# The deep part, the second attention and the last feed-forward joined into one program block, with the attentions' constants made inside the parts ahead

### What is the reference?

```python
x = x + _L0_attn_ref(_layernorm(x, axis=-1), ...)   # mamba
x = x + _L0_ffn_ref(_layernorm(x, axis=-1), ...)    # experts, top 2 of 8
x = x + _L1_attn_ref(_layernorm(x, axis=-1), ...)   # linear attention
x = x + _L1_ffn_ref(_layernorm(x, axis=-1), ...)    # experts, top 2 of 8
x = x + _L2_attn_ref(_layernorm(x, axis=-1), ...)   # softmax attention, distance decay: "decay"
x = x + _L2_ffn_ref(_layernorm(x, axis=-1), ...)    # eight three-layer nets, gated: "deep"
x = x + _L3_attn_ref(_layernorm(x, axis=-1), ...)   # rotary, 64-wide causal window: "window"
x = x + _L3_ffn_ref(_layernorm(x, axis=-1), ...)    # gated 128 to 512, two 512x512 layers, back to 128: "f3"
```

### Which lines change?

The constants of an attention (zeroed operands, constant columns, masks, scaled weights) become generators that the part ahead steps through: the second expert part makes those of the decay attention, the deep part those of the window attention. Their weights are loaded there too. Zeroing that ScalarE and GpSimd did is VectorE's now. The deep part, the window attention and the last feed-forward share one block. The window attention's first norm sweep is taken between the deep part's last additions; three of four norm chunks of the last feed-forward and two of its pairs of products are placed in the window attention's last steps, and its weights load once the deep part is over. In both attentions VectorE splits the first two tiles (and in the window rotates them) with buffers of their own, and GpSimd the rest. The early ScalarE operation with Silu goes. The residual copy with its bias moves from VectorE to GpSimd.

```diff
+def experts(k, r, early, first):
...
+                if early:
+                    early.load(sp)
...
+                masks = early.masks(pool) if early else iter(())
+                columns = early.columns(pool) if early else iter(())
                 for i in range(NT):
+                    if 2 <= i < NT - NB:
+                        next(masks, None)
+                    if i >= NT - NY:
+                        next(columns, None)
                     pool.wait_ge(s_yw, i + 1)
                     index = xg[:, i % NB, P:P + 1].bitcast(U32)
                     nc.gpsimd.indirect_dma_start(answers, bass.IndirectOffsetOnAxis(index, 0), yw[:, i % NY, :], None)\
...
+                zeros = early.zeros(v) if early else iter(())
                 for i in range(-2, NT + 1):
...
+                    if i >= 0:
+                        next(zeros, None)
...
+            window.load(sp)
...
+            pool.wait_ge(window.s_zero, 1)
+            for _ in window.masks(pool):
+                pass
+            for _ in window.columns(pool):
+                pass
...
+            zeros = window.zeros(v_)
+            for q in range(units + 1):
+                next(zeros, None)
+                if q < units:
+                    weigh(q)
+                if q:
+                    add_up(q - 1)
...
+                xt = k.X[:, c * CT:(c + 1) * CT, :]
+                v_.tensor_tensor(xt, bank[1 + c][:].rearrange("p (i d) -> p i d", i=CT), xt, ALU.add).then_inc(s_x, 1)
+                after_add(dve, c, s_x)
...
+    def zeros(self, e):
+
+        for a in [self.mp] + self.qp + self.kp:
+            e.memset(a[:], 0.0)
+            yield
+        for r in range(self.RV):
+            e.memset(self.V[:, r], 0.0)
+            yield
+        for r in range(self.R):
+            for half in (slice(0, 4), slice(4, 8)):
+                last = e.memset(self.kT[:, r, half], 0.0)
+                if half.start == 0 or r < self.R - 1:
+                    yield
+        if not self.windowed:
+            last = e.memset(self.norm2max[:], 0.0)
+        last.then_inc(self.s_zero, 1)
+        yield
...
+    def ready(self, engine):
+
+        engine.wait_ge(self.s_fixed, 1)
+        engine.wait_ge(self.s_mask, self.MASKS[self.windowed])
+        engine.wait_ge(self.s_scaled, 1)
...
+        def tensor(pe):
+            m.ready(pe)
+            norm.turn(pe, 0, bank[7])
+            for y in range(EARLY):
+                qkv(pe, y)
+            turn_q(pe, 0)
+            turn_k(pe, 0)
+            turn_q(pe, 1)
+            for y in range(FIRST, T + 2):
...
+        def rotate(engine, e, y):
+
+            engine.wait_ge(s_raw, y + 1)
+            if y > OWN:
+                engine.wait_ge(s_hi, y)
+            done, n = (s_rot_v, 2 * y) if y < OWN else (s_rot_p, 2 * (y - OWN))
+            mine, to = rot[who(y)], turned[who(y)][:].rearrange("p a h (d e) -> p e (a h) d", e=2)
+            pairs = raw[:, y % 2, 0:2 * P].rearrange("p (h d e) -> p h d e", d=HD // 2, e=2)
+            for i, (x, a) in enumerate(((0, 0), (1, 1), (1, 0), (0, 1))):
+                f = cs[:, y, a, None, :].to_broadcast([P, 2 * HEADS, HD // 2])
+                last = e.tensor_tensor(mine[:, i], pairs[:, :, :, x], f, ALU.mult)
+            last.then_inc(done, 1)
+            engine.wait_ge(done, n + 1)
+            e.tensor_tensor(to[:, 0], mine[:, 0], mine[:, 1], ALU.subtract)
+            e.tensor_tensor(to[:, 1], mine[:, 2], mine[:, 3], ALU.add).then_inc(done, 1)
+            engine.wait_ge(done, n + 2)
+
+        def split(engine, e, y):
+            engine.wait_ge(s_hi, y + 1)
+            done, n = (s_sp_v, y) if y < OWN else (s_sp_p, y - OWN)
+            split_in_parts(k, engine, n, qk_of(y), qp[y % 2], kp[y % 2], left[who(y)], done, first=False, e=e)
+
+        def vector_head(dve, c, added=None):
+
+            if c == 1:
+                wait(dve, added, 1 if added else 0)
+                norm.stats(dve, 0)
+            if c == C - 1:
+                norm.rows(dve, 0)
+                wait(dve, added, C if added else 0)
+                norm.stats(dve, 1)
+
+        def vector(dve):
+            v = nc.vector
+            if not windowed:
+                for c in range(C):
+                    vector_head(dve, c)
+            m.ready(dve)
+            for y in range(OWN):
                 if windowed:
+                    rotate(dve, v, y)
...
+            for y in range(OWN):
+                split(dve, v, y)
...
+            norm.rows(dve, 1)
...
+        def gpsimd(pool):
+            norm.power(pool, 0)
+            norm.power(pool, 1)
+            m.ready(pool)
+            for y in range(OWN, T):
+                if windowed:
+                    rotate(pool, nc.gpsimd, y)
+                split(pool, nc.gpsimd, y)
+                if y == 4 and not windowed:
+                    nc.gpsimd.tensor_tensor(X0[:], k.X[:], bo[:, None, :].to_broadcast([P, T, P]), ALU.add)\
+                        .then_inc(s_x0, 1)
...
+    TURNS = {(15, 2): 0, (15, 5): 1, (16, 0): 2}
+    STATS = {(14, 0): 0, (14, 3): 1, (14, 6): 2}
+    ROWS = {(15, 0): 0, (15, 3): 1, (15, 6): 2}
+    TAKES = {(15, 3): 0, (15, 6): 1, (16, 0): 2}
+    PAIRS = {(16, 2): 0, (16, 4): 1}
+    LATE = 4
+
+    def tensor_step(self, pe, y, w):
+        if (y, w) in self.TURNS:
+            self.norm.turn(pe, self.TURNS[y, w], self.k.bank[6])
+        if (y, w) in self.PAIRS:
+            self.pair(pe, self.PAIRS[y, w])
+
+    def scalar_step(self, act, y, w):
+        if (y, w) in self.TAKES:
+            self.norm.take(act, self.TAKES[y, w], self.k.bank[6])
+
+    def vector_step(self, dve, y, w):
+        if (y, w) in self.STATS:
+            dve.wait_ge(self.added, (self.STATS[y, w] + 1) * CT)
+            self.norm.stats(dve, self.STATS[y, w])
+        if (y, w) in self.ROWS:
+            self.norm.rows(dve, self.ROWS[y, w])
...
+                                           op1=ALU.mult).then_inc(self.s_a, 1)
+                    if n == 0:
+                        dve.wait_ge(self.added, k.T)
+                        self.norm.stats(dve, C - 1)
+                    if n == 1:
+                        self.norm.rows(dve, C - 1)
...
+        window = Mixer(k, "window", windowed=True)
+        k.part_sems += window.sems
+        deep_norm, window_norm = Norm(k, ((0,), (1,), (2,), (3,))), Norm(k, ((0,), (1, 2, 3)))
+        last = LastFeedForward(k, Norm(k, ((0,), (1,), (2,), (3,))), out)
+        with window.tmp, softmax_mixer(k, window, window_norm, last) as (w, head):
+            with deep(k, deep_norm, window) as (d, done):
+                pass
+            with ExitStack() as tmp:
+                last.allocate(done, tmp)
+                with nc.Block() as block:
+                    @block.sync
+                    def _(sp):
+                        d.sync(sp)
...
+                        d.tensor(pe)
+                        w.tensor(pe)
+                        last.tensor(pe)
...
+                        d.vector(dve, head)
+                        w.vector(dve)
+                        last.vector(dve)
```

More of the change, by code:

```diff
@@ L1695, in linear, with deep @@
         k.end_norm()
-def deep(k):
+@contextmanager
+def deep(k, norm, window):
     nc, t, C, T, E = k.nc, k.t, k.C, k.T, k.E
-    L0, bank = k.L, k.bank
+    L0, bank = norm.L0, k.bank
     RING, PROBS, COMB, START = 12, 8, 11, 12
@@ new lines, in gpsimd @@
+        def gpsimd(pool):
+            g = nc.gpsimd
+            for c in range(C):
+                norm.power(pool, c)
+            g.memset(sel[:], 0.0).then_inc(s_sel, 1)
+            g.memset(v3[:], 0.0)
+            g.memset(both[:], 0.0).then_inc(s_z, 1)
+            for part in range(3):
+                pool.wait_ge(s_sel, part + 1)
+                g.affine_select(out=sel[:], in_=sel[:], compare_op=ALU.not_equal, fill=1.0, base=-E * part,
+                                pattern=[[-1, E], [0, P]], channel_multiplier=1).then_inc(s_sel, 1)
+            pool.wait_ge(window.s_zero, 1)
[3 more added lines that the diff above has]
+                pass
@@ new lines, in turn_q, with turn_k, turn_maxima @@
+        def turn_q(pe, y):
+            if y >= EARLY - 1:
+                wait(pe, s_raw, min(y + 2, T))
+            wait(pe, s_qT, y)
+            turn(pe, y, qp, 6, s_tq)
+        def turn_k(pe, y):
+            wait(pe, s_q2, y - 2)
+            turn(pe, y, kp, 5, s_tk)
+        def turn_maxima(pe, y):
+            pe.wait_ge(s_mp, 5 * y + 5)
+            pe.wait_ge(s_kT, 2 * min(y + 3, T))
+            for g in range(G):
+                last = nc.tensor.transpose(bf16_bank(5)[:, g * P:(g + 1) * P],
+                                           mp[:, 2 * g:2 * g + 2].rearrange("p h s d -> p (h s d)"), k.identb[:])
+            last.then_inc(s_mt, 1)
@@ new lines, in masked, with first_pass @@
+        def masked(out):
+            dst = out[:, 0:2 * HW].rearrange("p (j q) -> p j q", j=2)[:, :, HW - MW:HW]
```

(207 more changed lines are left out.)

1559 lines of the change are left out of this document (686 added, 873 removed).

### What does the profiler show before the change?

How to read it: one execution, slowest core, us unless ns; L and a number is a source line. 1 busy time by engine, 2 the same in 40 slices (tenths; PEclk the granted TensorE clock), 3 DMA queues, 4 the chain that set the end, 5 groups by cost and what they waited for, 6 DMA issues and landing times. The chain is left out here.

```text
span 1441.8 us, 25141 instructions
## 1 busy us (share of the span) xinstructions
PE 1115.3 (77%) x8340; PEld 716.9 (50%) x8349; DVE 888.5 (62%) x2941; ACT 695.1 (48%) x1263; POOL 560.6 (39%) x716
## 2 busy tenths in 40 slices
PE   8886777778198362499827999859964999879998
PEld 3322222236188352499815777624322677644545
DVE  3599889986456555355478888544664778750100
ACT  2785456644044211122246888627644888632221
POOL 6288879863634316333443222020016655100000
PEclk9899999999589765699959999969985999989999
DMA  2996000001422206111120000020000000020000
GB/s 59 181 214 109 0 0 1 0 1 41 154 62 57 88 1 214 47 46 47 31 71 2 3 2 2 2 46 0 1 10 0 2 3 3 3 83 1 15 0 15
DMA packets 80455, 58.31 MB, mean 40 GB/s; under 512 B 14043, under 2 KB 69221, under 8 KB 80326
## 3 DMA queue, kind: packets, MB, share of 16 engines
q1 hardware_dynamic: 74630, 45.20, 13.9%
q0 software_dynamic: 4544, 9.38, 1.9%
q10 hardware_dynamic: 1152, 2.10, 0.4%
HBM read 28.13 MB, written 28.52 MB: 39 GB/s over the span
## 5 line engine op out<-in xcount | busy, mean ns | idle before, releaser
L654 PE MATMUL bank<-hC,ident 128*128 128x512 f32 x256 | 135.4, 654 | 48.8 <-POOL hC L939 46.8
L939 POOL TENSOR_TENSOR hC<-h,Cs 128x1024 f32<-128x1024 f32 x64 | 150.6, 2353 | 50.1 <-DVE h L838 49.9
L838 DVE TENSOR_TENSOR_SCAN h<-bank,state,dBx 128x512 f32<-128x512 f32 x128 | 157.3, 1270 | 3.5 <-POOL dBx L932 1.5
L1314 POOL DMA_INDIRECT moe_answers<-moe_yw,moe_xg x78 | 83.1, 1066 | 139.9 <-DVE moe_yw L1491 82.1
L2339 DVE CUSTOM_DVE_ANT_0 decay_below<-bank,decay_q_mask 128x256 bf16<-128x256 f32 x256 | 97.5, 419 | 19.9 <-PE bank L2152 19.2
L2339 DVE CUSTOM_DVE_ANT_0 window_below<-bank,window_q_mask 128x192 bf16<-128x192 f32 x256 | 80.5, 353 | 40.3 <-PE bank L2152 38.5
L654 PEld LDWEIGHTS bank<-hC,ident 128*128 128x128 f32 x256 | 47.3, 202 | 112.3 <-POOL hC L939 71.4
L751 ACT ACTIVATE bank<-dt,A 128x512 f32<-128x512 f32 x128 | 83.2, 683 | 28.4 <-DVE h L838 27.2
L2279 ACT ACTIVATE decay_pb<-bank 128x512 f32<-128x512 f32 x128 | 76.2, 598 | 34.0 <-PE bank L2167 33.4
L1385 PE MATMUL bank<-moe_xgT,moe_wac 128*128 128x128 f32 x624 | 87.1, 285 | 6.5 <-issue 4.1
L1400 PE MATMUL bank<-moe_wd,moe_hT 128*128 x624 | 83.1, 278 | 5.5 <-DVE moe_hT L1478 2.6
(11 more groups left out here) (465 smaller groups left out, 2845.9 us busy)
## 6 DMA issues: line engine op xcount, KB each, us to landing
moe_slots<-blank SPq DMA_DIRECT2D x16, 1040.0 KB, 15.9
moe_xg<-moe_slots SPq DMA_DIRECT2D x78, 65.0 KB, 1.8
moe_wa<-in_moe_w SPq DMA_DIRECT2D x2, 2048.0 KB
moe_back<-moe_answers SPq DMA_DIRECT2D x8, 256.0 KB, 5.4
moe_back<-moe_answers ACTq DMA_DIRECT2D x8, 256.0 KB, 6.0
moe_wu<-in_moe_wu SPq DMA_DIRECT2D x1, 2048.0 KB
deep_w<-in_deep_w SPq DMA_DIRECT2D x3, 512.0 KB, 5.1
moe_answers<-moe_yw,moe_xg POOLq DMA_INDIRECT x78
```

The lines of the kernel that those rows point to most:

```text
L654: last = nc.tensor.matmul(sum_bank(hh)[:], k.ident[:], hC[:, u % 2, hh, :], start=(n == 0), stop=(n == NS - 1))
L838: v.tensor_tensor_scan(h[:, u % 2, hh, :], decay_bank(u, hh)[:], dBx[:, u % 2, hh, :], state[:, n, hh:hh + 1], ALU.mult, ALU.add).then_inc ...
L939: g.tensor_tensor(hC[:, u % 2], h[:, u % 2], Cs[:, u % 2, None, :].to_broadcast([P, H, CW]), ALU.mult).then_inc(q_hC, 1)
L1314: nc.gpsimd.indirect_dma_start(answers, bass.IndirectOffsetOnAxis(index, 0), yw[:, i % NY, :], None)\
```

### What were the times without the change?

| what | value |
|---|---|
| median of 3 runs | 1440.54 us (1438.91 to 1444.34) |
| profiled execution, its own time | 1443.5 us |
| its span | 1441.8 us |
| busy in the span: PE / DVE / ACT / POOL | 77% / 62% / 48% / 39% |
| mean granted TensorE clock | 0.892 of full speed |

### What happened to the run time?

The edit saved 2.3% of the run time.

| | before | after |
|---|---|---|
| median | 1439.72 us (1438.55 to 1444.34, 4 runs) | 1408.53 us (1406.22 to 1409.71, 4 runs) |
| profiled execution, its own time | 1443.5 us | 1409.14 us |
| its span | 1441.8 us | 1407.4 us |
| mean granted TensorE clock | 0.892 | 0.901 |

The ratio of after to before is 0.9774, with a 95% interval of 0.9758 to 0.9789: 31.2 us less.

The account below looks back on a forecast made before the run. The prediction took three serial heads, through which TensorE mostly waits, as where the change acts. Its terms, -8 - 13 - 11 + 5 = -27, took 1440.5 to 1413.5 us; predicted 1414 us, range 1402 to 1428.

Parts of the forecast that it names:

- three heads: Starts of the last attention and feed-forward parts, where TensorE mostly waits; the change was to shorten them by 8, 13 and 11 us.
- The decay attention's head, predicted -8: First zeroing of keys to first maximum pass: 26.9 us to become 19, as zeroing and masks leave.
- The window attention's head, predicted -13: Deep part's last additions to first maximum: 31.5 us to become 18.5; constants leave, norm starts earlier, VectorE takes two tiles.
- The last feed-forward's head, predicted -11: First instruction to first hidden layer: 23.0 us to become about 12; norm chunks, weights and pairs move into the attention's tail.
- The 22 memsets in the deep part, predicted +4: Deep part: some 22 memsets of 0.48 us, two more per step, overrun VectorE and stall TensorE: +4 us.
- The same memsets in the expert part, predicted +1: Expert part: the same memsets placed on VectorE there cost +1 us.
- The strongest case against: Memsets and norm pieces stall TensorE in full stretches, some 35 us against 32: 1444 us; slower by over 0.5%: chance 0.02.

### Why was the prediction right, but for one step?

The prediction was 1414 us with a range of 1402 to 1428; the kernel took 1408.53 us, against 1439.72 before. **The main cause: three heads, through which TensorE mostly waits, became shorter: the decay attention's by 7.5 us, the window attention's by 18.0 and the last feed-forward's by 9.6.** Put back alone, the rotation and split on GpSimd take 8.4 of the window's 18.0 and the norm pieces all of the last feed-forward's 9.6. With what was given back elsewhere the traces differ by 32.0 us from the second expert part on, and the medians by 31.2.

1. *The decay attention's head, predicted -8: right in size, but the reason given covers only a part.* From the last addition to X to the first maximum pass 29.3 us became 21.8; the attention as a whole gained 7.2. (The head before begins with GpSimd's zeroing at 731.01, not with ScalarE's at 731.71.) The reason given was that zeroing and masks leave the head. Who splits the first two tiles is not the cause: with GpSimd splitting all tiles of this attention again, as before, the kernel took 1408.04 us, no more. But two more things left the head, which the prediction did not count. Before, VectorE copied the raw values of tile 1 only at 748.77, behind norm statistics (2.41 us from 742.66) and a memset (1.76 us from 746.85), and TensorE's first turn waited for that copy until 749.39, though GpSimd had split tile 0 by 747.15; after, these statistics start at 732.43, ahead of the first projection. And the residual copy with its bias, on GpSimd now, held VectorE from 756.38 to 758.66, up to the first maximum pass at 758.59, whose products had ended by 756.92: by an estimate from these rows, up to 1.7 us of the 7.5. How the 7.5 us divide among constants, norm and copy is not shown. That the gain comes so near to 8 is in part luck, as two of its sources were not counted.

2. *The window attention's head, predicted -13: right in what it counted, and the attention's whole came out a little larger.* In the stretch that the prediction took, from the end of the deep part's last additions to the first maximum pass, 31.5 us became 16.5, so -15.0; the additions themselves, with the norm sweep between them, take 1.5 longer. From the last deep product to the first maximum pass 38.4 us became 25.0, so -13.4. Behind the first maximum the first second pass came another 4.6 us earlier, which the sum did not have: 18.0 in all. (Before, GpSimd still made a mask there, from 1103.03 to 1106.46, and TensorE's granted clock was 0.50, the lower level of 1.2 GHz, in the ten us from 1105; after, it was 0.79 in the eight us from 1082. Which of the two counts is not shown.) The window's last steps gave 2.6 back, where the norm of the next part now sits; -15.4 stays. Both causes that the prediction named, the constants out of the head and the first two tiles on VectorE, count. Of the 18.0 us, 8.4 go back when GpSimd rotates and splits all of the window's tiles (1416.33 us, 7.6 over the changed kernel). The other 9.6 come from what else was changed there, the one block, the early norm sweep and the constants, which were not tried one by one. Making the constants in the head with VectorE and GpSimd costs 16.3 us (1424.14 us).

3. *The last feed-forward's head, predicted -11: right, and slightly oversized.* 32.4 us from the window attention's last second pass to the first result of the last feed-forward's first 512x512 layer became 22.8. With the norm pieces and the pairs put back behind the attention, in the same block and with the same early loads, that stretch is 32.6 us again and the kernel takes 1415.03 us, 5.9 more. The cost in the attention's tail, 2.6 us, was not in the sum. Nor was the clock: between 1246 and 1264 us TensorE now works at the full granted clock, 1.00, while with the pieces put back it was 0.77 up to 1256 and 0.65 behind.

4. *The 22 memsets in the deep part, predicted +4: this step failed.* The deep part from its first layer to its last weighed product took 108.8 us before and 108.0 after; without the memsets its layers start over 101.1 us, with them over 100.9. The prediction added memsets at their recorded 0.48 us to a VectorE that was busy 7.79 of 10 us, and called that an overrun. Start to start the bill is another: a memset between the unit's sum and the next product adds 0.27 us to a unit (1.41 to 1.68), two add 0.54 to a step in which VectorE waited 0.60. They fit, by a hair (9.68 of 10 us busy, TensorE at 10.00). The starts in the trace before do not give this price either: there another memset follows after 0.53 us (1077.10, 1077.63) and a norm operation after 0.40 (1075.11, 1075.51), and by either two would have overrun the wait. The rule behind the step holds past that edge: one more operation of 512 values in 18 units cost 7.8 us (1416.14 us) and took TensorE down to 7.87 of 10.

5. *The same memsets in the expert part, predicted +1: nothing to see.* From the second expert part's first hidden layer to its last addition it is 128.7 us before and 129.1 after.

Without the step that failed the sum would have been -31, beside 31.2 measured. That this is so close is in part luck: the window attention gave 2.4 us more than its term (15.4 for 13), the last feed-forward 1.4 less and the decay attention 0.8 less. The strongest case against, that memsets and norm pieces take back more than the heads give, is answered by points 3 to 5: they took back 2.6 us in the window attention's tail, the decay attention's later steps took 1.3 more, and nothing was lost in the deep part.

What stays open: what the constants alone cost in the window's head before, where three engines shared them, since block, norm sweep and constants were not tried one by one; and how the decay attention's 7.5 us divide.

### What carries over to other kernels?

Side work fits into a loop that another engine bounds as long as what it adds from start to start, not its recorded duration, is below the wait that is already in each step. What it adds depends on the operations beside it (a memset 0.27 us in the deep part's loop, 0.54 behind another memset), so try it in its place: here two operations per step were free, and one more in each unit cost 7.8 us. In a pipeline's first tiles the latency of the chain counts and not the throughput, so an engine that is fast enough once the loop runs can still be the wrong one for the first two tiles, if a faster one is idle then; where the faster one has work of its own on the chain, as VectorE in the decay attention, the swap gave nothing. The next part's norm and first products belong in the tail of the part ahead, at a price of a few us there, and here what filled the seam also kept TensorE's granted clock at 1.00.

### What did the runs show of the hardware that was not expected?

- A memset of 128x512 on VectorE is recorded at 0.48 us, but what it takes depends on what follows: in the deep part the product behind it starts 0.40 us after it, while in the window's head, with the constants made there, the next memset starts 0.54 us after it (ten in 5.35 us). Sums of recorded times are off both ways.
- VectorE can be slowed by GpSimd beside it. The same subtraction of the split, in the kernel after, for the first tile while GpSimd is idle and for the second while GpSimd rotates its first tile (1075.98 to 1077.50):

```profile
1074.30 0.29 DVE L2773 TENSOR_TENSOR window_pb<-window_turned,window_qp 128x128 f32<-128x128 f32 x1
...
1076.74 0.50 DVE L2773 TENSOR_TENSOR window_pb<-window_turned,window_qp 128x128 f32<-128x128 f32 x1
```

  Likewise the first four rows of the norm: 2.67 us before, beside GpSimd's selects, 1.12 after, with GpSimd idle. Not every operation of GpSimd does it: the rotation at 1071.37 took its 0.90 us beside GpSimd's power of 2.27 us that began at 1070.98. The Trainium skill (SBUF — State Buffer, section SBUF: two separate sides) says that VectorE and GpSimd share a pair of ports, which one of them holds for a whole instruction: VectorE for an operation in a two-port mode, or for one with two inputs in SBUF if GpSimd's operation reads there too. By that the trace agrees in that the subtraction, with two inputs, took 0.50 against 0.29. Whether the norm's rows, with one tensor input, ran in a two-port mode the trace does not tell.
- A seam of a few us costs TensorE more than its idle time: the granted clock was 0.65 in the products behind the seam where the norm pieces stood there, and 1.00 where they had moved ahead.
